# ScalarE empties the ring of gathered rows eight turns ahead, and copies the carry first in a step of the maxima

## The edit

Before the loop of maxima ScalarE now empties turns 1 to 8 in a loop of their own, so in the loop the part that is emptied belongs to the turn nine after the one of the step (it was the next one). In `maxima` the wait for the scan and the copy of the carry come first, ahead of the distances and the Relu.

```diff
+AHEAD = 8
@@
             def maxima(s, par):

                 g = groups_of(ACTE, s, 1)[0]
+                A_scan.wait(act, s + 1)
+                copy(carry[:, :, ds(g + 1, 1)], run_max[par][:, :, GE - 1:GE]).then_inc(ev("A_carry"), 1)
                 A_se.wait(act, s)
                 for k in range(G):
                     one = ds(s * G + k, 1)
@@
                 act.wait_ge(ev("A_dist"), s + 1)
                 A_sc.wait(act, s - 1)
                 A_se.on(nc.scalar.activation(SE[par], distance_a, ACT.Relu, scale=-1.0, bias=one_col[:]))
-                A_scan.wait(act, s + 1)
-                copy(carry[:, :, ds(g + 1, 1)], run_max[par][:, :, GE - 1:GE]).then_inc(ev("A_carry"), 1)
                 act.wait_ge(ev("A_trb"), s + 1)
@@
             for part in range(PARTS - 1):
                 empty_part(0, part, src_i)
-            with act.Fori(0, (TURNS - 1) // 2) as it:
+            with act.Fori(0, AHEAD) as it:
+                for part in range(PARTS - 1):
+                    empty_part(it + 1, part, src_i)
+            with act.Fori(0, (TURNS - 1 - AHEAD) // 2) as it:
                 for half in range(2):
                     for part in range(PARTS):
                         step = half * PARTS + part
                         if part < PARTS - 1:
-                            empty_part(it * 2 + (half + 1), part, src_i)
+                            empty_part(it * 2 + (half + 1 + AHEAD), part, src_i)
                         maxima(it * (2 * PARTS) + step, step % 2)
             act.sem_inc(l3_rows, EXTRA)
-            with act.Fori((TURNS - 1) * PARTS // 2, STEPS // 2) as it:
+            with act.Fori((TURNS - 1 - AHEAD) * PARTS // 2, STEPS // 2) as it:
                 for par in range(2):
                     maxima(it * 2 + par, par)
```

## The computation

```python
def _L3_gnn_ref(feat, efeat, W_msg, b_msg, W_attn, b_attn, src, dst):
    w_m = (efeat @ W_msg + b_msg).reshape(E, in_f, -1)
    w_a = (efeat @ W_attn + b_attn).reshape(E, in_f, -1)
    h_src = feat[src][:, :, None]
    e1 = w_m * h_src
    e2 = w_a * h_src
    seg_max = jax.ops.segment_max(e2, dst, num_segments=N)
    ex = jnp.exp(e2 - seg_max[dst])
    denom = jax.ops.segment_sum(ex, dst, num_segments=N)
    attn = ex / denom[dst]
    ft = jax.ops.segment_sum(e1 * attn, dst, num_segments=N)
    return ft.sum(axis=1)
# x = _layernorm(x + _L3_gnn_ref(x, edge_attr_16, ..., src, dst), axis=-1)
```

## Where the time went without the edit

| | before |
|---|---|
| median of 3 runs | 5750.41 us (5749.15 to 5752.19) |
| profiled execution, own time / span | 5755.31 us / 5753.1 us |
| busy share PE, PEld, DVE, ACT, POOL | 77%, 55%, 75%, 51%, 56% |
| busy from 3500 to 3600 us (maxima): PE, DVE, ACT, POOL | 81.96, 83.17, 70.65, 78.23 us |
| busy from 4350 to 4400 us (maxima, ring done): PE, DVE, ACT, POOL | 40.60, 40.62, 33.24, 0.00 us |
| VectorE idle before a scan, 3500 to 4300 us | 101.2 us in 65 waits of its own issue, 42.2 us in 43 waits for ScalarE's carry |
| GpSimd waiting for ScalarE's staged indices, 3500 to 4300 us | 26.4 us in 23 waits |

### One profiled run, no edit

One profiled execution on the slowest core, in us unless ns is written; L12 is line 12 of the kernel. 1 busy time (PEld: TensorE's weight loads), 2 busy tenths in 40 slices (PEclk: granted clock), 3 DMA queues, 4 the chain that ended last, 5 costly groups with the idle time before them and its releaser, 6 DMA issues. The chain is left out here.

```text
span 5753.1 us, 126215 instructions
## 1 busy us (share of the span) xinstructions
PE 4416.9 (77%) x29811; PEld 3188.6 (55%) x29812; DVE 4334.6 (75%) x7296; ACT 2936.5 (51%) x6356; POOL 3203.2 (56%) x2462
## 2 busy tenths in 40 slices
PE   0248885777748888867886678888887999999994
PEld 0236663666536656645665667677776455555552
DVE  4756662555549999966664788888888899999998
ACT  1436662656513333315663067777776555555552
POOL 2048772666637777736775267777770344444442
PEclk9999996878868888878998899999999999999997
DMA  2434332444423333323333133433442222222221
GB/s 86 168 75 91 93 89 56 119 115 114 116 65 82 78 78 78 79 64 75 89 91 84 40 71 77 78 76 77 77 77 63 64 66 66 65 66 66 66 66 25
DMA packets 386172, 455.76 MB, mean 79 GB/s; under 512 B 150616, under 2 KB 318314, under 8 KB 386001
## 3 DMA queue, kind: packets, MB, share of 16 engines
q1 hardware_dynamic: 315926, 435.08, 27.1%
q0 software_dynamic: 68640, 19.90, 5.2%
q10 hardware_dynamic: 1560, 0.18, 0.0%
HBM read 400.43 MB, written 52.05 MB: 79 GB/s over the span
## 5 line engine op out<-in xcount | busy, mean ns | idle before, releaser
L639 POOL DMA_INDIRECT work<-table,work x990 | 1210.8, 1223 | 839.6 <-issue 506.1
L1670 PE MATMUL bank<-msplit,work 125*128 125x208 bf16 x8910 | 1043.8, 272 | 95.4 <-DVE wide L1011 41.6
L624 POOL DMA_INDIRECT ring<-table,stage x660 | 797.8, 1209 | 408.7 <-issue 269.8
L1670 PEld LDWEIGHTS bank<-msplit,work 125*128 125x128 bf16 x8910 | 824.8, 105 | 154.0 <-DVE wide L1011 43.4
L661 POOL DMA_INDIRECT wide<-x_table,wide x495 | 611.3, 1235 | 322.2 <-issue 136.2
L685 ACT ACTIVATE wide<-wide 125x240 f32 (+2 forms) x715 | 313.3, 447 | 819.0 <-DVE wide L1034 375.3
L1446 DVE TENSOR_TENSOR_SCAN work<-work,carry,bank 128x375 f32<-128x375 f32 x600 | 562.8, 980 | 198.2 <-issue 142.5
L681 POOL TENSOR_TENSOR work<-work 125x768 f32<-125x768 f32 x200 | 364.6, 1823 | 594.0 <-ACT work L897 594.0
L1680 PE MATMUL bank<-wide 125*128 x2700 | 405.0, 199 | 346.0 <-issue 249.9
L1011 DVE TENSOR_TENSOR wide<-bank,work 125x416 f32<-125x416 f32 (+1 forms) x825 | 443.9, 543 | 279.2 <-PE bank L1670 276.7
L1680 PEld LDWEIGHTS bank<-wide 125*128 125x128 bf16 x2700 | 261.7, 100 | 582.2 <-issue 515.6
(11 more groups left out here) (259 smaller groups left out, 8545.3 us busy)
## 6 DMA issues: line engine op xcount, KB each, us to landing
wide<-S_dram SPq DMA_DIRECT2D x240, 480.0 KB, 3.4
work<-pen_dram SPq DMA_DIRECT2D x300, 187.5 KB
work<-key_dram SPq DMA_DIRECT2D x165, 281.2 KB, 4.0
work<-in_dst_flat SPq DMA_DIRECT2D x200, 183.1 KB
work<-ef_parts SPq DMA_DIRECT2D x500, 72.5 KB
S_dram<-work SPq DMA_DIRECT2D x60, 480.0 KB, 2.5
wide<-rel_dram SPq DMA_DIRECT2D x55, 468.8 KB
ef_parts<-wide SPq DMA_DIRECT2D x330, 58.6 KB
```

The source lines that it names most:

```text
L624: pool.indirect_dma_start(out=ring[:, k, 0:width], out_offset=None, in_=source, in_offset=bass.IndirectOffsetOnAxis(ap=stage[:, k:k + 1].b ...
L639: pool.indirect_dma_start(out=tring[par][:, NT + k, :], out_offset=None, in_=source, in_offset=bass.IndirectOffsetOnAxis(ap=tstage[par][:, ...
L1670: ins = mm(bank[:, j % 4, c * 256:c * 256 + UW], oh[par][:, m, (2 * j + c) * P:(2 * j + c) * P + 128], parts[:, q, m, :, :].rearrange("p f ...
```

## Measured

Slower: a run takes 0.52% more time than it did.

The kernel became slower: 5778.83 us median (5776.28 to 5782.98, 5 runs) against 5751.28 us for the kernel before in the same runs, a ratio of 1.0052 with a 95% interval of 1.0038 to 1.0065, so +27.6 us. The profiled execution took 5778.46 us, its span 5776.6 us.

A forecast was written before the change was run, and what follows sets the result against it. VectorE was taken to set the pace in the maxima, busy 83% of the time. Sum: 5750.4 + 29 (stall) + 1 (following parts) - 0 (early carry) = 5780 us, range 5748 to 5788.

The forecast's parts named there:

- The size of the wait: Start of the maxima: ScalarE must empty 111 gathers before its first carry, so VectorE stands for about 29 us.
- The next parts: Steps after the first carry: parts come every 4.54 us against steps of some 3.7, losing another microsecond at most.
- The early carry: Maxima: copying the carry earlier gains 0 us; if the 43 waits were real, 59 us over 1,118 us of maxima.
- The gap is VectorE's loop: Before every second scan of the maxima: the 0.99 to 1.7 us idle is VectorE's two-step loop turning over.
- Nothing gives the stall back: Rest of the maxima: VectorE's pace after the ring equals that during it, so rows ready earlier buy no time.

## Looking back

### Why the time rose by 28 us, as forecast

**The main cause: one wait of 25.7 us at the start of the maxima.** ScalarE copies the carry that each scan needs from the scan before, and it carries out its instructions in the order in which they are listed. The change put the emptying of turns 1 to 8 of the ring ahead of the first carry. So the carry after the first scan, ready to be copied at 3324.5 us, began at 3350.39, behind the last part that GpSimd had brought, and VectorE, which sets the pace of the maxima, stood for 25.69 us. From the first gather to the second scan took 143.73 us before and 171.58 after, +27.85. The depth proves it: with six turns ahead in place of eight the kernel took 5745.36 us against 5744.59 (no difference clear of noise), with ten 5806.02 us (+61), and the wait for the carry measured none, 25.69 and 61.27 us. The Trainium skill says the same of the order in "Perfetto Trace Analysis", section "Per-engine timelines": ScalarE, VectorE and GpSimd are "strict FIFO". The trace agrees: the copy's input was there 26 us before it began.

**The size of the wait** was forecast from the rate of the gathers: 111 of them at 1.515 us each, with landing and copies, would make the first carry begin 170.4 us after the first gather, and VectorE stand for 29 us. The carry began after 170.87 us. The pace held: beside the look-ups the first 111 gathers were issued one in 1.523 us on average. The second scan was 27.85 us late and not 29, because the forecast took it to wait for the carry in the kernel before as well; there it had waited for TensorE (1.32 us idle), well after the carry's copy.

**The next parts** were forecast to cost a microsecond at most; from the second scan to the end of the maxima it was 2.22 us more, since three more scans waited for a carry that stood behind a part (1.65, 1.63 and 1.04 us), and 1.67 us of it lay ahead of the fifth scan. This term was too small by half, and weighs little. It is luck that the two misses, 1.2 us too much and 1.2 us too little, cancel in the sum.

**The early carry** was forecast to be worth 0 us, although 42.2 us of waits in 800 were put down to it. With it alone the kernel took 5743.96 us against 5744.59 (ratio 0.9990 to 1.0009), and VectorE's idle time before scans stayed: 142.0 us in 800 where it was 143.4. What told this ahead of the run were the distances in time. Before, a scan that "waited for the carry" began 0.89 us after the carry's end, and the same gap of 0.99 us stood where the carry had ended 1.12 us before. Where a scan really waits, it starts sooner behind the copy: 0.50 us in the stall (the carry's end at 3350.60, the scan at 3351.10), and 0.30 us in the kernel whose VectorE loop had four steps (3913.81 and 3914.11).

**The gap is VectorE's loop.** With four steps in a turn of its loop in place of two, the long gap stood before every fourth scan, and the kernel took 5712.04 us against 5750.40. The trace of the kernel before shows what takes the time: each turn of the loop begins with two loads of scheduled numbers into registers, 0.69 and 0.54 us on average, and in each of 107 turns the scan began 0.34 us after the second one's end, with the copied carry already there. The gaps were 1.33 us on average (143.4 us in 108 gaps). The branch took 56 ns, ahead of the loads, while VectorE was still at work. No run left the loads out. The Trainium skill gives about 600 ns as the floor of such a load ("DMA: Bandwidth & Descriptors", section "Latency and other measured facts"). The trace agrees with the size (0.61 us on average) and not with a floor, as the shortest took 0.353 us.

**Nothing gives the stall back.** Rows that lie ready eight turns earlier let GpSimd issue its last gather sooner (at 4191.5 us of the span and not 4317.7), but VectorE's pace had not hung on it: from the second scan to the last it took 1113.7 us before and 1115.1 after. With six turns ahead, where no stall stands in front, it was 1112.3 us, and the kernel no faster.

The head start alone, with the carry at its old place, cost 34 us (5778.86 against 5744.59, ratio 1.0048 to 1.0079), as much as the whole change within the intervals. With the early carry alone no cost showed either, so none of the loss that these runs can tell comes from the order in the step.

### What to carry to other kernels

Work that is pulled ahead on an in-order engine is in front of everything else on that engine, so its last transfer must be in before the first thing that the pacing engine needs: count the transfers, multiply by their pace, and compare with the time that there is (here six turns fitted and eight did not). A wait that the profile puts down to a release is worth removing only if the waiting instruction starts right behind that release; where it starts most of a microsecond later, and the same gap stands where the release came earlier, look at the waiting engine's own list first, its register loads too, which the profile does not count as busy. And rows fetched early buy nothing for an engine that has never waited for them.

### What the runs showed of the hardware

The look-up stage was longer in every kernel with a head start, where gathers ran beside all or nearly all of it. These rows are VectorE's one-hot compares in bf16, from 3180 to 3330 us, first of the kernel before, where gathers ran in the first part of the stage only, then of the kernel after, where they ran all through (instructions, busy us, mean ns):

```profile
L1387 DVE TENSOR_SCALAR wide<-wide,lows 125x1875 bf16<-125x1875 bf16 x22 | 15.4, 744 | 4.3 <-DMA wide<-key_dram 4.3
```

```profile
L1391 DVE TENSOR_SCALAR wide<-wide,lows 125x1875 bf16<-125x1875 bf16 x22 | 17.6, 841 | 4.6 <-DMA wide<-key_dram 4.6
```

One compare took 841 ns in place of 744 (803 to 805 in the other three kernels with a head start), and the time from the first gather to the first scan rose from 139.62 to 143.09 us, of which the compares make 2.2. Over all kernels it was 141.9 to 143.1 us with a head start and 138.3 to 139.6 without. In the kernel with six turns ahead it was 141.90 us, and there it lies on the path, but 2 or 3 us are too few to show in its time. VectorE's multiplies and reductions of the same stage kept their length (805 and 802 ns, 792 and 789 ns).

VectorE's loads of scheduled numbers did not take their time by how many numbers they load. In the kernel before, the first load of a turn, of four numbers, took 0.35 to 1.07 us, and the second, of two, 0.52 to 0.65. With four steps in a turn the first, of six, took 1.41 to 1.52 us, and the second, of four, 0.34 to 0.42.
